# Eight-core cross-attention and mixture-of-experts block: feed-forward places shifted, two buffers for scaled heads, ScalarE order, routing band by transfers

### Which function is being tuned?

```python
q  = _ln(_fp8_linear_pertensor(ln_out, wq, wq_scale, q_in_scale).reshape(b, s, g, hpg, d), qln_w, qln_b)
k  = _ln(_fp8_linear_pertensor(ln_out, wk, ...).reshape(b, s, g, d), kln_w, kln_b)
v  = _fp8_linear_pertensor(ln_out, wv, ...).reshape(b, s, g, d)
core = _gqa(q, k, v).reshape(b, s, nh * d)
qx = _ln(_fp8_linear_pertensor(ln_out, wqx, ...))
kx, vx = jnp.split(jnp.einsum('bsi,oi->bso', cond, w_kv_x), 2, axis=-1)      # kx through _ln too
xout = _gqa(qx, kx, vx).reshape(b, s, nh * d)
catq = _div_clamp_fp8(jnp.concatenate([core, xout], axis=-1), proj_smooth)
x = x + jnp.einsum('bsi,oi->bso', catq, wproj) * (proj_in_scale * proj_w_scale)
# feed-forward on layernorm(x): E, I, K = 8, 176, 2 and two shared experts of the same size
scores = jax.nn.softmax(x @ gate_w.T); topk_w, topk_idx = jax.lax.top_k(scores, K)
topk_w = topk_w / jnp.sum(topk_w, axis=-1, keepdims=True)
y = sum over the chosen experts of topk_w * (silu(x @ w1) * (x @ w3)) @ w2
out = x + y + silu(x @ sw1) * (x @ sw3) @ sw2
```

### What was edited?

Six edits. (1) For the first two tiles each up projection, with its tanh and products, goes one place forward in the step, beginning in (0, "early"), and the down projections begin one place later, in (1, "mid"); two of them share (3, "early"). (2) The scaled heads `cat` get two buffers, so that scaling a quarter waits for the quantising of four steps back and no longer of three. (3) ScalarE takes the "mid" tanh right behind the exponential, ahead of copying the values and scaling the heads; in step j = 0 it scales both halves of the heads in one go, ahead of the exponential where the feed-forward runs. (4) Splitting the quantised input of the cross queries into two parts moves on VectorE from step j = 0 to j = 1. (5) The band is made of ten transfers of a row of ones into zeroed rows, in place of two passes of GpSimd over 32 x 1792. (6) GpSimd makes two small constants in steps (0, 0) and (0, 1) that it made in (1, 0) and (1, 2).

```diff
@@ -56,10 +56,9 @@
     return 4 * j + blk if j < 2 else 8 + 2 * (j - 2) + (blk - 1)
 
 
-UP_AT = {(0, "mid"): (0,), (1, "early"): (1,), (1, "mid"): (2,), (1, "late"): (3,), (2, "early"): (4,), (2, "mid"): (5,),
-         (3, "early"): (6,)}
-DOWN_AT = {(1, "early"): (0,), (1, "mid"): (1,), (1, "late"): (2,), (2, "early"): (3,), (2, "mid"): (4,), (3, "early"): (5,),
-           (3, "end"): (6,)}
+UP_AT = {(0, "early"): (0,), (0, "mid"): (1,), (1, "early"): (2,), (1, "mid"): (3,), (1, "late"): (4,), (2, "early"): (5,),
+         (2, "mid"): (6,)}
+DOWN_AT = {(1, "mid"): (0,), (1, "late"): (1,), (2, "early"): (2,), (2, "mid"): (3,), (3, "early"): (4, 5), (3, "end"): (6,)}
 UP_AT_DRAIN = {(0, "mid"): (0,), (0, "late"): (1,), (1, "fill"): (2,), (1, "mid"): (3,), (1, "late"): (4,), (2, "early"): (5,), (2, "late"): (6,)}
 GATE_AT_DRAIN = {(0, "mid"): (0,), (1, "early"): (1,), (1, "mid"): (2,), (1, "late"): (3,), (2, "early"): (4,), (3, "early"): (5, 6)}
 TANH_AT_DRAIN = {(0, "mid"): (0,), (1, "early"): (1,), (1, "mid"): (2,), (1, "late"): (3,), (2, "early"): (4,), (2, "mid"): (5,), (3, "early"): (6,)}
@@ -101,6 +100,7 @@
         ident16 = sb("ident16", [P, P], BF16)
 
         expert_rows = sb("expert_rows", [P, 2 * NU * P], BF16)
+        ones_row = sb("ones_row", [1, I], BF16)
         tri = sb("tri", [P, E, E])
         minus_half = sb("minus_half", [P, 12])
         inv_in = sb("inv_in", [P, 8])
@@ -152,7 +152,7 @@
         rinv = sb("rinv", [P, 8])
         probs = sb("probs", [P, 4, P])
         pT = sb("pT", [P, 4, P])
-        cat = sb("cat", [P, 8, P], BF16)
+        cat = sb("cat", [P, 2, 8, P], BF16)
         catm = sb("catm", [P, 8, P], BF16)
         catq = sb("catq", [P, 8, P], BF16)
 
@@ -360,7 +360,10 @@
             sp.dma_start(w_down[:, 0:full, :], w2[0:full * P, :].rearrange("(p c) n -> p c n", p=P)).then_inc(s_wd, 16)
             sp.dma_start(w_down[0:FI - full * P, full, :], w2[full * P:FI, :]).then_inc(s_wd, 16)
             residual(1)
-            sp.wait_ge(band_made, 1)
+            sp.wait_ge(pad_zeroed, 4)
+            for e in range(NE):
+                sp.dma_start(expert_rows[e:e + 1, I * e:I * e + I], ones_row[0:1, :]).then_inc(band_made, 16)
+            sp.wait_ge(band_made, 16 * NE)
             for q in range(1, 4):
                 sp.dma_start(expert_rows[32 * q:32 * q + 32, :], expert_rows[0:32, :]).then_inc(bands_copied, 16)
             for t in range(2, TILES + 2):
@@ -398,15 +401,6 @@
                                         pattern=[[-1, P]], channel_multiplier=1))
 
             identity(ident)
-
-
-            def expert_band():
-                rows = expert_rows[0:32, :]
-                pool.wait_ge(pad_zeroed, 3)
-                made(pool.affine_select(out=rows, in_=rows, compare_op=ALU.is_ge, fill=0.0, base=0,
-                                        pattern=[[1, 2 * NU * P]], channel_multiplier=-I))
-                pool.affine_select(out=rows, in_=rows, compare_op=ALU.is_ge, fill=0.0, base=I - 1,
-                                   pattern=[[-1, 2 * NU * P]], channel_multiplier=I).then_inc(band_made, 1)
 
 
             def setup_later(t, j):
@@ -430,15 +424,9 @@
                     load_proj(2)
                     load_proj(3)
                 if (t, j) == (0, 0):
-                    expert_band()
-                if (t, j) == (1, 0):
-
-                    pool.wait_ge(ln1_pow, by(2, t + 1, 2))
                     identity(ident16)
-                if (t, j) == (1, 2):
+                if (t, j) == (0, 1):
                     made(pool.memset(tri[:, :, :], 1.0))
-
-                    pool.wait_ge(p_ready, by(4, t, j))
                     made(pool.affine_select(out=tri[:, :, :], in_=tri[:, :, :], compare_op=ALU.is_ge, fill=0.0, base=-1,
                                             pattern=[[1, E], [-1, E]], channel_multiplier=0))
                     made(pool.memset(comb3[:, :, :], 0.0))
@@ -591,11 +579,11 @@
                     if not has(t2, j2):
                         return
                     act.wait_ge(pv_done, by(4, t2, j2 + 1))
-                    t3, j3 = back(t, j, 3)
-                    act.wait_ge(quant_step, by(20, t3, 5 * j3 + 5))
+                    t4, j4 = back(t, j, 4)
+                    act.wait_ge(quant_step, by(20, t4, 5 * j4 + 5))
                     for i in range(4):
                         lc = 4 * half + i
-                        last = act.activation(cat[:, lc, :].rearrange("p (b s) -> p b s", b=2), value_head(lc), ACT.Copy,
+                        last = act.activation(cat[:, j2 % 2, lc, :].rearrange("p (b s) -> p b s", b=2), value_head(lc), ACT.Copy,
                                               scale=inv_smooth[:, 8 * j2 + lc:8 * j2 + lc + 1])
                     last.then_inc(cat_scaled, 1)
 
@@ -653,8 +641,9 @@
                     act.wait_ge(proj_done, by(16, t - 1, 16))
                     act.activation(condT[:, :, :].rearrange("p c n -> p (c n)"), bank[T_BANK[0]][:, 0:H],
                                    ACT.Copy).then_inc(condT_ready, 1)
-                if j == 0:
+                if ffn(t - 2) and j == 0:
                     scale_cat(0)
+                    scale_cat(1)
 
                 if ffn(t - 2) and j == 0:
                     act.wait_ge(comb_transposed, by(1, t - 2, 1))
@@ -665,6 +654,10 @@
                     act.wait_ge(soft_step, by(16, t1, 4 * j1 + 2))
                     act.wait_ge(p_ready, by(4, t2, j2 + 1))
                     act.activation(ex[:, :, :], shifted[:, :, :], ACT.Exp, scale=SCALE).then_inc(exp_done, 1)
+                tanh("mid")
+                if j == 0 and not ffn(t - 2):
+                    scale_cat(0)
+                    scale_cat(1)
                 if j > 0:
                     evac_values()
 
@@ -674,7 +667,6 @@
                     spread_out(0)
                     spread_out(1)
                     spread_out(2)
-                tanh("mid")
                 if ffn(t - 2) and not last_tile(t - 2) and j == 0:
                     spread_out(0)
                 if j == 0:
@@ -687,7 +679,8 @@
                     spread_out(2)
                 if ffn(t - 2) and j == (1 if last_tile(t - 2) else 2):
                     spread_out(3)
-                scale_cat(1)
+                if j > 0:
+                    scale_cat(1)
                 if has(t, j):
 
                     act.wait_ge(rstd_step, by(44, t, 11 * j + 11))
@@ -703,7 +696,8 @@
         @block.vector
         def _(dve):
 
-            dve.memset(expert_rows[0:32, :], 1.0).then_inc(pad_zeroed, 1)
+            dve.memset(expert_rows[0:32, :], 0.0).then_inc(pad_zeroed, 1)
+            dve.memset(ones_row[:, :], 1.0).then_inc(pad_zeroed, 1)
             dve.memset(w_up[:, :, :, FI:256 * NU], 0.0).then_inc(pad_zeroed, 1)
             dve.memset(w_down[96:128, 2 * NU - 1, :], 0.0).then_inc(pad_zeroed, 1)
             in_scales = vec[:, V_IN:V_IN + 8].rearrange("p (a c) -> p a c", c=KC)
@@ -808,7 +802,7 @@
                 if has(t3, j3):
                     t4, j4 = back(t, j, 4)
                     clip, binade, magic, push, pull = quantise(
-                        quant_step, t3, cat[:, :, :].rearrange(flat), catm[:, :, :].rearrange(flat),
+                        quant_step, t3, cat[:, j3 % 2, :, :].rearrange(flat), catm[:, :, :].rearrange(flat),
                         catq[:, :, :].rearrange(flat), 20, 5 * j3,
                         lambda: dve.wait_ge(o_done, by(4, t4, j4 + 1)))
 
@@ -895,9 +889,10 @@
                     xclip, xbinade, xmagic, xpush, xpull = quantise(
                         xx_step, t, xs[:, 3].rearrange(flat), xm[:, 3].rearrange(flat),
                         xq[:, 3].rearrange(flat), 8, 1, nothing)
+
+
+                if has(t) and j == 1:
                     xhi, xlo = split_input(xx_step, t, (TX,))
-
-
                 yhi = ylo = nothing
                 if has(t) and has(t + 1) and j == 3:
                     yhi, ylo = split_input(xqkv_step, t + 1, (TQ, TK, TV))
@@ -917,7 +912,7 @@
 
                 def rank_before():
                     if due:
-                        dve.wait_ge(const_step, 11)
+                        dve.wait_ge(const_step, 10)
                         dve.wait_ge(gate_step, by(17, t - 2, 7))
                         dve.tensor_tensor(g_eq[:, :, :], g_eq[:, :, :], tri[:, :, :], ALU.mult).then_inc(gate_step, 1)
 
@@ -1283,8 +1278,8 @@
                     pe.wait_ge(s_wg, 16)
                 if (t, j) == (2, 0):
                     pe.wait_ge(s_up, 32)
-                    pe.wait_ge(const_step, 11)
-                    pe.wait_ge(pad_zeroed, 3)
+                    pe.wait_ge(const_step, 10)
+                    pe.wait_ge(pad_zeroed, 4)
                     pe.wait_ge(bands_copied, 48)
                 if has(t, j):
                     project(0)
```

### Where does the old version spend its time?

The page is one execution under the profiler, slowest core; times in us unless marked ns, Lnnn a source line. Parts: engine busy times, 40 slices in busy tenths (PEclk is TensorE's granted clock), DMA queues, the critical chain, the costliest instruction groups (busy, mean ns, idle before and its releaser), DMA issues.

```text
span 297.3 us, 6283 instructions; the slowest of 8 cores (292.9 to 297.3 us)
## 1 busy us (share of the span) xinstructions
PE 252.1 (85%) x2071; PEld 183.9 (62%) x2071; DVE 228.4 (77%) x737; ACT 171.2 (58%) x406; POOL 164.4 (55%) x335
## 2 busy tenths in 40 slices
PE   2376788797679779979899989898899989999996
PEld 1034354464546546758577756577477758998995
DVE  6868579999889789897577999995566877776341
ACT  2126479579497666685556765957246776531320
POOL 6439977679368483928437184909237290332031
PEclk9997999999999897999999999999799999999999
DMA  5999999940000400000000001000000000000000
GB/s 82 171 194 234 288 299 226 250 90 2 0 2 2 103 0 0 2 1 2 0 3 0 20 1 37 0 2 2 1 2 0 20 18 2 2 2 2 0 20 18
DMA packets 6576, 15.63 MB, mean 53 GB/s; under 512 B 1104, under 2 KB 3248, under 8 KB 6416
## 3 DMA queue, kind: packets, MB, share of 16 engines
q0 software_dynamic: 2304, 5.24, 11.5%
q1 hardware_dynamic: 4240, 9.98, 11.0%
HBM read 19.60 MB, written 0.52 MB: 68 GB/s over the span
## 4 chain that ended last, share of the span: by engine, by line
PE 45%; DVE 21%; POOL 16%; issue 9%; ACT 7%; DMA 1%; POOLq 0%; SPq 0%; DVEq 0%; ACTq 0%
PE bank L1238 13%; PE bank L1191 7%; PE bank L1250 7%; DVE stats L823 4%; PE bank L1200 4%; PE bank L1163 4%; PE bank L1319 3%; PE bank L1212 3%; POOL raw L507 3%; POOL rstd L500 2%; POOL rstd L501 2%; ACT qkT L560 2%; ACT raw L695 2%; DVE raw L833 2%; DVE xp L769 2%
## 5 line engine op out<-in xcount | busy, mean ns | idle before, releaser
L1200 PE MATMUL bank<-w_attn,xp 128*128 128x512 f16 x192 | 54.4, 412 | 9.8 <-DVE xp L769 9.7
L465 POOL TENSOR_TENSOR act_ff<-gu,combs 128x256 f32<-128x256 f32 x28 | 21.1, 755 | 69.0 <-DVE gu L866 57.5
L1238 PE MATMUL bank<-xnT,w_up 128*128 128x128 f32 x448 | 55.2, 277 | 0.0
L1238 PEld LDWEIGHTS bank<-xnT,w_up 128*128 128x128 f32 x448 | 52.3, 192 | 1.3
L823 DVE BATCH_NORM_STATS2 stats<-raw 128x6 f32<-128x128 f32 x192 | 41.1, 279 | 10.0 <-ACT raw L568 9.7
L1163 PEld LDWEIGHTS bank<-ident,raw 128*128 128x128 f32 x192 | 23.7, 148 | 29.8 <-ACT raw L695 11.9
L1163 PE MATMUL bank<-ident,raw 128*128 128x128 f32 x192 | 31.6, 290 | 12.0 <-ACT raw L695 7.1
L598 ACT ACTIVATE cat<-bank,inv_smooth 128x128 bf16<-128x128 f32 x128 | 36.0, 376 | 9.3 <-PE bank L1212 8.1
L568 ACT ACTIVATE raw<-bank 128x512 f32<-128x512 f32 x48 | 29.5, 614 | 19.2 <-PE bank L1200 9.8
L560 ACT ACTIVATE qkT<-bank,vec,ln_scale 128x512 f32<-128x512 f32 x48 | 38.4, 801 | 0.7 <-PE bank L1163 0.6
L1200 PEld LDWEIGHTS bank<-w_attn,xp 128*128 128x128 f16 x192 | 18.2, 104 | 27.9 <-issue 14.2
(11 more groups left out here) (130 smaller groups left out, 453.4 us busy)
## 6 DMA issues: line engine op xcount, KB each, us to landing
w_attn<-in_w_blocks POOLq DMA_DIRECT2D x12, 256.0 KB, 11.9
w_kv<-in_kv_blocks SPq DMA_DIRECT2D x4, 512.0 KB, 9.5
w_proj<-in_proj_blocks POOLq DMA_DIRECT2D x4, 512.0 KB, 14.3
w_up<-in_w1T SPq DMA_DIRECT2D x1, 1760.0 KB, 15.3
w_up<-in_w3T SPq DMA_DIRECT2D x1, 1760.0 KB, 24.1
w_down<-in_w SPq DMA_DIRECT2D x1, 1664.0 KB, 29.3
xin<-in_x SPq DMA_DIRECT2D x4, 128.0 KB, 5.6
cin<-in_cond SPq DMA_DIRECT2D x4, 128.0 KB, 5.4
```

The costliest lines, as they stand in the source:

```text
L1200: last = nc.tensor.matmul(dst, xp[:, ty, part, c, :], w_attn[:, i, c, :], start=(c == 0 and part == 0), stop=(c == KC - 1 and part == 1))
L1238: last = nc.tensor.matmul(dst, w_up[:, w, c, at:at + P], xnT[:, fu % 2, c, :], start=(c == 0), stop=(c == KC - 1))
```

### How long did it take before?

| what | before |
| --- | --- |
| median of three runs | 297.21 us (297.16 to 298.62) |
| profiled execution, span of its slowest core | 297.3 us |
| spans of its eight cores | 292.9 to 297.3 us |
| TensorE busy | 252.1 us (85%) |
| VectorE busy | 228.4 us (77%) |
| ScalarE busy | 171.2 us (58%) |
| GpSimd busy | 164.4 us (55%) |
| chain that ended last, TensorE / VectorE / GpSimd / "issue" | 45% / 21% / 16% / 9% |

### Did it help?

Change in run time: -3.5%.

| | before | after |
| --- | --- | --- |
| median of six runs | 297.30 us (296.91 to 298.62) | 287.11 us (286.21 to 287.86) |
| ratio | | 0.9649, 95% interval 0.9624 to 0.9673 |
| profiled execution, span of its slowest core | 297.3 us | 286.0 us |
| spans of its eight cores | 292.9 to 297.3 us | 281.1 to 286.0 us |
| TensorE / VectorE / ScalarE / GpSimd busy | 252.1 / 228.4 / 171.2 / 164.4 us | 250.6 / 226.1 / 171.6 / 160.5 us |

What follows compares the result with a forecast made beforehand. The prediction took TensorE to set the pace where the feed-forward acts, VectorE and GpSimd in the first tiles. It summed 3.5 + 0.5 + 0.9 + 0.8 = 5.7 us, kept 4.9, and forecast 292.3 us, range 289.0 to 296.5 us.

Steps and rivals of the forecast that it cites:

- new places of the feed-forward: Over two feed-forward tiles, down projections one place later find the weighted activation ready: 3.5 of 3.6 us TensorE waiting goes.
- split of the cross queries' input: On VectorE, moving 1.08 + 0.61 us from j = 0 into looser j = 1 gives 0.5 us in second tile, 0.3 us for the rest.
- ScalarE's new order: In step j = 0, early head scaling helps the 2.9 us wait, but the second up projection delays the exponential: counted 0.
- waits that come back: From the summed 5.7 us only 4.9 us is kept, as some waits come back elsewhere.
- What it counted for the band: In the first tiles, GpSimd's pass ended at 30.56 us, statistics were there at 29.67: 0.9 us back; transfers use an idle queue.
- The 0.5 us for the split input: In step j = 3, TensorE's 0.9 us wait for the split input should go as a unit leaves: 0.5 us.
- A better order can win 9 us at most in the two tiles: TensorE is busy 60.5 of 65 us per feed-forward tile, so order can win 4.5 us per tile, 9 us for two.

### Why was the prediction wrong?

It had the direction and the main mechanism right and the size wrong: 4.9 us forecast, 10.4 us measured. The steps that failed are terms of its sum. The new places of the feed-forward were counted at 4.0 us and measured 6.0 to 6.7; the split of the cross queries' input at 0.8 us and measured 2.1; ScalarE's new order was put at nothing and measured 1.1 us in the time and 2 us in the traces; and 0.8 us was taken off for waits that come back, with no row for it. What it counted for the band, 0.9 us, does not show in the time of the slowest core.

**The main cause, shown.** A step (t, j) works on tile t and quarter j of the heads, beside the feed-forward of two tiles earlier. In step j = 1 of each of the first two tiles that have feed-forward, the kernel before ran a down projection at the very end of TensorE's step, whose input GpSimd weights only after the heads' normalisation and the probabilities. TensorE's waits on core 5, which kept its full clock, from the start of (2, 0) to that of (4, 0), before:

```profile
PE bank L1250 <- POOL act_ff L465: 4.1, 2, 2.2
PE bank L1163 <- ACT raw L695: 3.9, 3, 1.4
PE bank L1319 <- ACT qkT L560: 1.0, 2, 0.5
PE bank L1250 <- ACT combs L586: 0.6, 2, 0.3
```

The same core, step (3, 1) before:

```profile
204.80 1.04 POOL L517 TENSOR_TENSOR probs<-ex,rinv 128x512 f32<-128x512 f32 x1
...
205.80 1.59 POOL L465 TENSOR_TENSOR act_ff<-gu,combs 128x256 f32<-128x256 f32 x2
...
206.57 1.13 PE L1250 MATMUL bank<-w_down,act_ff 128*128 128x256 f32 x4 [2.19 <-POOL act_ff L465]
```

And the same step after, on another core at full clock:

```profile
182.42 1.46 POOL L453 TENSOR_TENSOR act_ff<-gu,combs 128x256 f32<-128x256 f32 x2
...
195.73 1.03 PE L1245 MATMUL bank<-w_down,act_ff 128*128 128x256 f32 x4
...
197.18 1.04 POOL L505 TENSOR_TENSOR probs<-ex,rinv 128x512 f32<-128x512 f32 x1
...
198.18 1.59 POOL L453 TENSOR_TENSOR act_ff<-gu,combs 128x256 f32<-128x256 f32 x2
```

GpSimd is no quicker: from the step's first copy to its weighting it is 16.2 us before (189.64 to 205.80) and 15.5 us after (182.68 to 198.18). What changed is the reader: the last down projection of the step (at 195.73) now takes a unit that was weighted at the step's start (at 182.42). The step went from 19.8 to 15.8 us; 1.0 us of that is a down projection that moved to j = 3, and 1.0 us the split (below). With the old places put back into the changed kernel, the ratio to the kernel before rose from 0.965 to 0.987, the step was 19.6 us and the waits for the weighted activation were 4.5 us again. With the new places alone in the kernel before, the ratio was 0.980. So the places are worth 2.0 to 2.2 points of the 3.5, some 6 to 6.7 us.

**Point by point**

- *The down projections' wait goes, 3.5 us, and 0.5 us of the wait for the split input.* The wait did go, in every kernel with the new places. The term was too small: 4.0 us where the places measured 6.0 to 6.7. Moving the down projections alone was worth 1.7 points (5.0 us). On cores at full clock for the whole run it was 3.1 to 3.7 us (289.3 to 289.8 us against 292.9 and 293.0), about what was counted: the waits for the weighted activation (4.1 us) and of the same down projections for the spread routing weights (0.6 us) went, and 1.6 us came at the next up projection. What the prediction left out there is the clock: six of eight cores before lost 1.7 us in step (3, 1) behind the wait, and with the down projections moved none did. It also left out the wait of the scores for ScalarE (1.0 us), which an up projection in (0, "early") now fills. Moving the up projections forward too gave a little more, 0.980 against 0.983, with overlapping intervals: an up projection of 2.0 us went from j = 3 to j = 0, by which step (2, 3) fell from 14.7 to 13.0 us and (3, 0) grew from 14.3 to only 15.6 us. The 0.5 us for the split input was wrong in kind: that wait stayed at 0.9 us.
- *ScalarE's new order in step j = 0 gives nothing, since the exponential is pushed back.* This step failed. Its premise was right (in step (3, 0) the exponential starts 11.0 us behind the step's first copy instead of 9.6), but the chain that TensorE waited for does not run through the exponential. As the trace reads, it runs through the heads' scaling: the second half of it stood right ahead of the normalised queries. In the changed kernel with order and buffer put back:

```profile
183.31 1.15 ACT L586 ACTIVATE cat<-bank,inv_smooth 128x128 bf16<-128x128 f32 x4
184.31 1.68 ACT L683 ACTIVATE raw<-raw,shift,rstd 128x128 f32<-128x128 f32 x4
```

  With both put back, step (3, 0) is 15.6 us instead of 14.6 and that wait of TensorE is 1.4 to 1.5 us instead of 0.4. That is 2 us over two tiles in the traces; the ratio was 0.9685 against 0.9649, 1.1 us, with overlapping intervals. Order and second buffer were not tried apart, but the traces speak for the order: before, ScalarE stood 1.20 us in step (3, 0) until VectorE had quantised the quarter before, and with one buffer and the new places no scaling waits for that any more in these tiles.
- *Moving the split of the cross queries' input to j = 1 gives 0.8 us in all.* Too small by more than half: with it put back the ratio was 0.7 points higher (2.1 us). It counted 0.5 us in the second tile, where the steps show 1.1 to 1.2 us, and 0.3 us for all the rest. It missed that in the feed-forward tiles VectorE carries the same lateness into j = 1, where an up projection waits for its product: step (3, 1) is 16.8 us with the split in j = 0 and 15.8 us without.
- *Taking the band off GpSimd gives 0.9 us and the ten transfers cost nothing.* In the time of the slowest core the gain is not there: with GpSimd making the band in the changed kernel the ratio was 0.963 against 0.965, no difference that can be measured. In the traces both a gain and a cost are. Step (0, 1) is 10.2 to 10.3 us, some 0.5 us shorter than before (10.8 us) and 1.3 us shorter than with the band back on GpSimd (11.6 us); of these 1.3 us, 0.8 belong to a small constant that GpSimd then makes behind the band, so that it takes up the statistics at 30.85 us instead of 30.03 before. The transfers stand behind a load that waits for the first tile's output, their issue takes 7 us, and the first projection of the third tile waits 2.5 us for them. Most of that is hidden, since it would otherwise wait 1.9 us for VectorE. The fastest core of each execution is 1.0 us or more shorter with the transfers (281.0 to 281.7 us against 282.7 to 282.9). Why the slowest core shows nothing of it is not shown; it is one whose clock fell early in the run in either kernel.
- *0.8 us taken off, as some waits come back elsewhere.* The deduction had no row behind it. Only in part of the change does a wait come back: with the down projections moved alone, 1.6 us turned up at the next up projection, and moving the split takes it away again (with the split back, 1.3 us of it returned).
- *A better order can win 9 us at most in the two tiles.* From the start of (2, 0) to the start of (3, 3) it won 8.3 us (116.1 to 107.8 us) between one core of each kernel at full clock. The bound was sound and nearly all of it was won, where the prediction expected half. The rest of the 11.8 us between these two cores' spans lies outside: 1.2 us in (1, 0) and (1, 1), 1.4 us in the other steps of the first two tiles and ahead of them, and 0.9 us from (3, 3) on.

The main terms, each from its edit undone: 6.7 us places, 2.1 us split, 1.1 us ScalarE, none for the band, 9.9 us of 10.4. That they add up so nearly is partly luck, as each has an interval of 1.1 to 1.4 us to either side and the edits share waits: from the start of (2, 0) to the start of (3, 3), at full clock, undoing them costs 6.1, 1.9 and 2.1 us, 10.1 us where the whole change wins 8.3. The places of the two small constants were not tried apart.

**The clock, a side effect that does not carry the whole difference.** All eight cores before waited 2.2 us in step (3, 1), and behind that wait six of them were granted a lower clock. Windows of such a core (core 0) and of one that was spared (core 5), the granted clock in the third column from the end:

```profile
207.00:212.00 5.00, 4.90 (x13) 2.65 (x14) 1.59 (x3) 0.32 (x1) 0.91 (x2) 0.66 0.01 2
```

```profile
207.00:212.00 5.00, 5.00 (x26) 3.03 (x25) 3.01 (x10) 2.51 (x4) 0.39 (x1) 1.00 0.02 5
```

The mean of 0.66 mixes the levels of 1.2 and 2.4 GHz: 13 matmuls in the window instead of 26, and a step of 21.5 us instead of 19.8. The Trainium skill, "TensorE: Matmul & The Clock Gate", part 1, says that TensorE falls to 1.2 GHz after idling and returns to 2.4 GHz under load; the trace agrees in kind, with the fall behind the idle time, but two cores with the same 2.2 us kept 1.00. After the change no core falls from (2, 2) to (3, 2). Still this is not where the 10 us are: the slowest core is 4.4 us behind the fastest before (297.3 and 292.9) and 4.9 us after (286.0 and 281.1), since cores fall at other places earlier in the run, and the fastest cores alone differ by 11.8 us.

### What carries over to other kernels?

When TensorE waits for the last link of a long chain, move its reader a place later rather than the chain a little faster, and then look who waits next: here an up projection waited for VectorE until a smaller edit, the moved split, freed VectorE too. Add up every wait in the stage that the new order can fill, not only the one that names the moved instruction, and take nothing off for "waits that come back" without a row for it. Where the wait is long enough that the granted clock fell behind it in the trace, count that loss as a term of its own. Two waits of the same instruction hide each other: before counting the removal of one, look at how late the other one ends.

### What did the runs show of the hardware?

- A tiny transfer is not cheap to issue or to land. Ten rows of 0.3 KB took 6.97 us to issue on one queue, 0.7 us each, where three copies of 112 KB took 1.77 us, 0.6 us each. They landed 1.9 us after issue, nearly the 2.3 us of a 112 KB copy. The Trainium skill, "DMA: Bandwidth & Descriptors", section "Anatomy of one DMA — SWDGE (gpsimd) path", gives a transfer issued by GpSimd a fixed part of about 2.0 us; on SyncE's queue the trace is close to it, with 1.9 us at 0.3 KB.
- A VectorE instruction stretched until GpSimd's ended. In step (0, 0) before, VectorE's zln of 128x256 started 0.68 to 1.11 us into GpSimd's second pass over the band (1.67 us) and took 0.71 to 1.14 us on the eight cores, ending 0.14 to 0.16 us behind the pass on each. In the same step of the changed kernel, where no pass runs beside it, it took 0.40 us on all eight. With the band back on GpSimd it took 1.10 to 1.12 us on the three cores where it met the pass 0.7 us after its start. The Trainium skill, "SBUF — State Buffer", section "SBUF: two separate sides", says that VectorE and GpSimd share a port pair which one instruction holds to its end; the ends agree with that, though by the page the instruction would do its own 0.40 us only then. The two lines are of core 6 before and core 7 after.

```profile
29.57 1.14 DVE L1008 TENSOR_SCALAR zln<-xin,ln_mv,ln_r 128x256 f32<-128x256 f32 x1
```

```profile
28.64 0.40 DVE L1003 TENSOR_SCALAR zln<-xin,ln_mv,ln_r 128x256 f32<-128x256 f32 x1
```

- The granted clock falls at different steps on cores that run the same program: after the change core 5 had a mean of 0.57 in step (0, 1) and core 0 had 1.00, and the spans of the eight cores lay 4.9 us apart. The same wait does not always bring the fall: behind 2.2 us in step (3, 1) before six of eight cores fell, and behind 2.1 us in the changed kernel with the old places two of eight.
